# Layer two's first score weights are made from the first half of the scores, inside the program block of layer one

**Profiler page.** One profiled execution on the slowest core, in us unless ns is written; L12 is line 12 of the kernel. 1 busy time (PEld: TensorE's weight loads), 2 busy tenths in 40 slices (PEclk: granted clock), 3 DMA queues, 4 the chain that ended last, 5 costly groups with the idle time before them and its releaser, 6 DMA issues.

```text
span 1189.0 us, 14505 instructions
## 1 busy us (share of the span) xinstructions
PE 1023.1 (86%) x4822; PEld 516.1 (43%) x4822; DVE 821.6 (69%) x1389; ACT 590.2 (50%) x1204; POOL 554.0 (47%) x550
## 2 busy tenths in 40 slices
PE   4776789999983999999996899999999999788573
PEld 3454455554442555554442343444444343333131
DVE  5779889980346644443107688888988888898984
ACT  3567878860223111111136647666675766667541
POOL 0000000000120000000007889989898998999993
PEclk9685789999996999999997999999999999888888
DMA  8758888940000000000012333334333343344441
GB/s 279 233 195 285 285 290 303 316 169 1 1 1 10 1 1 1 1 1 1 18 47 80 126 109 138 126 120 142 115 130 130 124 142 118 126 133 142 138 138 37
DMA packets 64383, 141.18 MB, mean 119 GB/s; under 512 B 8744, under 2 KB 13616, under 8 KB 64304
## 3 DMA queue, kind: packets, MB, share of 16 engines
q1 hardware_dynamic: 64304, 140.22, 35.3%
HBM read 137.57 MB, written 2.62 MB: 118 GB/s over the span
## 4 chain that ended last, share of the span: by engine, by line
PE 24%; POOL 15%; issue 9%; DVE 2%; ACT 1%; POOLq 0%; ACTq 0%; DVEq 0%
PE bank L1601 9%; PE bank L697 9%; POOL z L1755 6%; POOL z L1763 3%; POOL big L1755 3%; PE bank L1571 2%; POOL big L1763 1%; PE bank L1586 1%; POOL big L1739 1%; PE bank L1577 1%; PE bank L1612 1%; DVE bank L1802 1%; POOL mst L1729 1%; PE bank L1551 1%; PE bank L1548 1%
## 5 line engine op out<-in xcount | busy, mean ns | idle before, releaser
L1755 POOL TENSOR_TENSOR z<-big 128x512 f32<-128x512 f32 x184 | 228.8, 1272 | 11.1 <-PE bank L1601 10.6
L1601 PE MATMUL bank<-z,ident 128*128 128x512 f32 x368 | 188.4, 645 | 37.0 <-DVE z L1809 30.8
L729 PE MATMUL bank<-z,big 128*128 128x388 bf16 x1024 | 171.1, 329 | 18.2 <-DVE z L798 18.2
L1713 ACT ACTIVATE bank<-big,alog 128x512 f32<-128x512 f32 x256 | 166.4, 685 | 40.1 <-DVE big L1791 24.1
L697 PE MATMUL bank<-big,z 128*128 128x512 fp8e4 x768 | 173.6, 379 | 1.0 <-PEq L705 1.0
L437 PE MATMUL bank<-big,z 128*128 128x512 fp8e4 x672 | 161.9, 387 | 0.2 <-DVE big L625 0.2
L514 ACT ACTIVATE z<-z 128x1024 f32<-128x1024 uint32 x128 | 134.7, 1054 | 40.1 <-DVE q_mem L554 39.8
L1802 DVE TENSOR_TENSOR_SCAN bank<-bank,state,z 128x512 f32<-128x512 f32 x94 | 116.7, 1282 | 40.9 <-POOL z L1755 17.5
L729 PEld LDWEIGHTS bank<-z,big 128*128 128x128 fp8e4 x1024 | 99.7, 97 | 89.4 <-DVE z L798 18.4
L625 DVE CAST big<-bank 128x1024 fp8e4<-128x1024 bf16 x96 | 117.1, 1221 | 26.0 <-PE bank L461 24.8
L1601 PEld LDWEIGHTS bank<-z,ident 128*128 128x128 f32 x368 | 72.7, 205 | 132.2 <-issue 59.0
(11 more groups left out here) (205 smaller groups left out, 1265.7 us busy)
## 6 DMA issues: line engine op xcount, KB each, us to landing
z<-in_adj_dram SPq DMA_DIRECT2D x128, 512.0 KB, 4.8
big<-bc_rows SPq DMA_DIRECT2D x256, 256.0 KB, 3.4
out_dram<-q_mem SPq DMA_DIRECT2D x8, 256.0 KB, 2.5
z<-in_L_gnn_conv_w_dram SPq DMA_DIRECT2D x1, 512.0 KB, 3.6
bc_rows<-big SPq DMA_DIRECT2D x8, 64.0 KB, 3.0
win<-in_L_gnn_w_in_dram SPq DMA_DIRECT2D x1, 256.0 KB, 2.7
wout<-in_L_gnn_w_out_dram SPq DMA_DIRECT2D x1, 128.0 KB
big<-in_L_gnn_W_dram SPq DMA_DIRECT2D x1, 64.0 KB, 1.8
```

The source lines that it names most:

```text
L729: last = nc.tensor.matmul(bank[r % 8][:, 0:ZW], at8[:, r, jb, :], z2[:, jb, 0:ZW], start=(jb == 0), stop=(jb == T - 1))
L1601: nc.tensor.matmul(Y[h][:, :], ident[:, :], w_pairs[pair(t)][h], start=first_of_chunk(t), stop=last_of_chunk(t)).then_inc(m["summed"], 1)
L1713: nc.scalar.activation(decay(t, h)[:, :], own(c)["dt"][h], ACT.Exp, scale=Aneg[:, h, n:n + 1])\
L1755: nc.gpsimd.tensor_tensor(w_pairs[pair(t)][h], own(c)["dtu"][h], bs[t % BUFS], ALU.mult)\
```

**Old kernel.**

- median of 3 runs: 1189.75 us (1189.4 to 1192.93)
- the profiled execution: 1191.09 us, its span 1189.0 us
- TensorE (PE) busy: 1023.1 us, 86% of the span
- VectorE (DVE) busy: 821.6 us, 69%
- ScalarE (ACT) busy: 590.2 us, 50%
- GpSimd (POOL) busy: 554.0 us, 47%
- layer two's matmuls (128x388), 1024 of them: 171.1 us busy, mean 329 ns
- idle on PE ahead of them: 18.2 us, ended by a DVE split

**Reference program.**

```
# layer one (L0): degree-normalised neighbour sum
adj1 = adj + eye(n);  dinv = sum(adj1, 1) ** -0.5
h = standardise_columns(x @ W.T + b)
x = layernorm(x + (dinv[:, None] * adj1 * dinv[None, :]) @ h)

# layer two (L1): softmax over neighbours
scores = x @ H_v
logits = where(adj != 0, adj * scores[None, :], -max)
e = where(adj != 0, exp(logits - max(logits, 1)), 0)
x = layernorm(x + (e / sum(e, 1)) @ x)
```

**Change tried.** The two blocks become one: what `fast_rest` did follows in `front`, without a block's end between. The shift of the exponential is now the largest score of the first four groups (the first half of the rows), reduced on GpSimd after the fifth group's normalisation factors; the range of all scores is reduced later, for the flag alone. Weights are made in three sets (groups 0 to 3, 4 and 5, 6 and 7). Scaling and splitting go by pairs of groups and are placed on VectorE and ScalarE between the ends of layer one's last groups. TensorE takes layer two's first six output rows, instead of four, group by group, begins them right behind layer one's last accumulation, and turns layer one's eighth group back after the first of them. Output row r uses bank (r + 2) mod 8 for r under 24, since layer one's last two groups occupy banks 0 and 1. The temporaries lie elsewhere, and the load of `w_in` waits until the scores are taken.

```diff
-                ytmp = [z2f[:, i * CH:(i + 1) * CH] for i in range(2)]
+                later = [z2f[:, (T // 2 + 4 * i) * ZW // 2:(T // 2 + 4 * i) * ZW // 2 + CH] for i in range(4)]
+                ytmp = later[2:4]
+                tmp_early = [later[0:2], [qf[:, 0:CH], qf[:, CH:2 * CH]]]
+                tmp_late = [[z1f[:, (2 * i + k) * CH:(2 * i + k + 1) * CH] for k in range(2)] for i in range(2)]
+                wt = st_a
+                res = qf[:, CH:2 * CH]
...
+                SETS = [(0, 4), (4, 6), (6, 8)]
+
+                def row_bank(r):
+                    return bank[(r + 2) % 8 if r < 24 else r % 8]
...
-                    pool.wait_ge(f_rng, 1)
+                        if k == NC // 2:
+                            pool.wait_ge(f_rng, 1)
+                            nc.gpsimd.partition_all_reduce(srange[:, 2:4], srange[:, 0:2], P,
+                                                           bass.bass_isa.ReduceOp.max).then_inc(f_all, 1)
+                    pool.wait_ge(f_rng, 2)
                     nc.gpsimd.partition_all_reduce(srange[:, 2:4], srange[:, 0:2], P,
                                                    bass.bass_isa.ReduceOp.max).then_inc(f_all, 1)
...
                             back(k - 1)
                         if k == NC - 1 and jb == 3:
                             back(NC - 2)
-                    back(NC - 1)
+
+                    def neighbours(r, jbs):
+                        for jb in jbs:
+                            last = nc.tensor.matmul(row_bank(r)[:, 0:ZW], at8[:, r, jb, :], z2[:, jb, 0:ZW],
+                                                    start=(jb == 0), stop=(jb == T - 1))
+                        if jb == T - 1:
+                            last.then_inc(g_mm, 1)
+
+                    pe.wait_ge(f_rd, 24)
+                    for g in range(NC):
+                        pe.wait_ge(e_z, g + 1)
+                        for r in range(6):
+                            neighbours(r, range(4 * g, 4 * g + 4))
+                        if g == 0:
+                            back(NC - 1)
                     pe.wait_ge(s_in, ALL_IN)
+                    pe.wait_ge(f_rd, T)
+                    for r in range(6, T):
+                        if r >= 8:
+                            pe.wait_ge(g_rd, bank_read(r))
+                        neighbours(r, range(T))
+
+                    pe.wait_ge(g_z, NC - 1)
+                    pe.wait_ge(g_rd, T - 7)
+                    pe_l3(0, 0, 2 * L3_EARLY)
+                    pe.wait_ge(mis_col, 1)
+                    pe.wait_ge(g_rd, T)
+                    nc.tensor.matmul(bank[7][0:1, 0:1], cs[:, 3:4], half[:, :], start=True, stop=True).then_inc(mis_tot, 1)
+                    pe_l3(0, 2 * L3_EARLY, 3 * L3_EARLY)
...
+
+                    def weight(i):
+                        lo, hi = SETS[i]
+                        if i == 0:
+                            act.wait_ge(f_sh, 1)
+                        act.wait_ge(f_sc, hi)
+                        nc.scalar.activation(wt[:, 4 * lo:4 * hi], srow[:, 4 * lo:4 * hi], ACT.Exp, bias=shift[:, 0:1])\
+                            .then_inc(f_w, 1)
+
+                    def parts(g):
+                        for i, index in ((0, first_of), (1, second_of)):
+                            for h in (g, g + 1):
+                                act.wait_ge(e_res, index(h))
+                                nc.scalar.copy(z2[:, 4 * h:4 * h + 4, i * D:(i + 1) * D], v4(tmp(h)[i])).then_inc(e_hi, 1)
+
+                    for k in range(6):
+                        turned_out(k)
                         if k >= 1:
                             norm(k - 1)
-                    norm(NC - 1)
+                    weight(0)
+                    turned_out(6)
+                    norm(5)
+                    parts(0)
+                    norm(6)
+                    parts(2)
+                    turned_out(7)
+                    weight(1)
+                    norm(7)
+                    parts(4)
+                    weight(2)
+                    parts(6)
...
                 @block.vector
                 def _(dve):
...
-                            seq(nc.vector.tensor_tensor_reduce(qf[:, 2 * D:3 * D], xs[:, r, :], hv_bc[:, :], 1.0, 0.0,
-                                                               ALU.mult, ALU.add, srow[:, r:r + 1]))
-
-                    for k in range(NC):
+                            ins = nc.vector.tensor_tensor_reduce(win[:, 0:D], xs[:, r, :], hv_bc[:, :], 1.0, 0.0,
+                                                                 ALU.mult, ALU.add, srow[:, r:r + 1])
+                            if r % 4 < 3:
+                                seq(ins)
+                            else:
+                                ins.then_inc(f_sc, 1)
+                        dve.wait_ge(f_sc, k + 1)
+
+                    def rows_in(k):
...
+
+                    def spread_of(rows):
+                        seq(nc.vector.tensor_reduce(srange[:, 0:1], srow[:, 0:rows], AX_X, ALU.max))
+                        seq(nc.vector.tensor_reduce(srange[:, 1:2], srow[:, 0:rows], AX_X, ALU.min))
+                        nc.vector.tensor_scalar(srange[:, 1:2], srange[:, 1:2], -1.0, None, ALU.mult).then_inc(f_rng, 1)
+
+                    def weight_columns(i):
+                        lo, hi = (4 * b for b in SETS[i])
+                        w0, w1 = 3 * D, 3 * D + 1
+                        dve.wait_ge(f_w, i + 1)
+                        seq(nc.vector.memset(z2[:, lo:hi, ZW - 1], 1.0))
+                        seq(nc.vector.tensor_copy(z2[:, lo:hi, w0], wt[:, lo:hi]))
+                        seq(nc.vector.tensor_tensor(wr[:, lo:hi], wt[:, lo:hi], z2[:, lo:hi, w0], ALU.subtract))
+                        seq(nc.vector.tensor_copy(z2[:, lo:hi, w1], wr[:, lo:hi]))
+                        seq(nc.vector.tensor_tensor(z2[:, lo:hi, w1 + 1], wr[:, lo:hi], z2[:, lo:hi, w1], ALU.subtract))
+
+                    def weighted(g):
+                        if g:
+                            dve.wait_ge(e_z, g)
+                        for h in (g, g + 1):
+                            nc.vector.tensor_tensor(v4(tmp(h)[0]), xs[:, 4 * h:4 * h + 4, :],
+                                                    bc(wt[:, 4 * h:4 * h + 4], 4), ALU.mult).then_inc(e_res, 1)
+
+                    def rest_of(g):
+                        for h in (g, g + 1):
+                            dve.wait_ge(e_hi, first_of(h))
+                            nc.vector.tensor_tensor(v4(tmp(h)[1]), v4(tmp(h)[0]), z2[:, 4 * h:4 * h + 4, 0:D],
+                                                    ALU.subtract).then_inc(e_res, 1)
+                        for h in (g, g + 1):
+                            dve.wait_ge(e_hi, second_of(h))
+                            nc.vector.tensor_tensor(z2[:, 4 * h:4 * h + 4, 2 * D:3 * D], v4(tmp(h)[1]),
+                                                    z2[:, 4 * h:4 * h + 4, D:2 * D], ALU.subtract).then_inc(e_z, 1)
+
+                    for k in range(6):
+                        rows_in(k)
                         if k >= 1:
                             score(k - 1)
-                    score(NC - 1)
-                    seq(nc.vector.tensor_reduce(srange[:, 0:1], srow[:, :], AX_X, ALU.max))
-                    seq(nc.vector.tensor_reduce(srange[:, 1:2], srow[:, :], AX_X, ALU.min))
-                    nc.vector.tensor_scalar(srange[:, 1:2], srange[:, 1:2], -1.0, None, ALU.mult).then_inc(f_rng, 1)
+                        if k == 4:
+                            spread_of(16)
                     dve.wait_ge(f_all, 1)
...
+                    nc.vector.tensor_scalar(shift[:, 0:1], srange[:, 2:3], -1.0, None, ALU.mult).then_inc(f_sh, 1)
+                    rows_in(6)
+                    weight_columns(0)
+                    weighted(0)
+                    score(5)
+                    rest_of(0)
+                    weighted(2)
+                    rest_of(2)
+                    rows_in(7)
+                    score(6)
+                    weight_columns(1)
+                    weighted(4)
+                    score(7)
+                    rest_of(4)
+                    weight_columns(2)
+                    weighted(6)
+                    rest_of(6)
+                    spread_of(T)
...
+                    dve.wait_ge(f_all, 2)
+                    seq(nc.vector.tensor_tensor(near[:, 0:1], srange[0:1, 2:3], srange[0:1, 3:4], ALU.add))
+                    seq(nc.vector.tensor_scalar(near[:, 1:2], near[:, 0:1], S_RANGE, None, ALU.is_le))
...
 
         front()
-        fast_rest()
         fits = nc.values_load(flag[0:1, 0:1], min_val=0, max_val=1)
```

More of the change, by code:

```diff
@@ L121, in build @@
         norm0 = sb("norm0", [P, 2])
+        shift = sb("shift", [P, 1])
+        wr = sb("wr", [P, T])
         bcol = sb("bcol", [P, 1])
@@ L213, in build @@
         f_w = sem("f_w")
+        f_sh = sem("f_sh")
+        f_sc = sem("f_sc")
         e_hi = sem("e_hi")
@@ L291, in v4 @@
```

(75 more changed lines are left out.)

**Predicted.** TensorE was taken to bound the kernel from the end of layer one to the end of layer two. Closing the border removes 20.5 us, the new wait adds 5.5: 15 us less, so 1174.5 us, range 1170 to 1179.

**Effect.** The kernel now needs 1.0% less time.

The changed kernel takes 1180.47 us in the median of 20 runs (1172.6 to 1192.39); the kernel before takes 1190.41 us in the median of its 20 runs (1188.25 to 1200.68). The ratio is 0.9898, 95% interval 0.988 to 0.9916: faster by about 12 us, 10 to 14. The two runs at 1190.28 and 1192.39 us were in a slower state of the chip and are left out of the ratio. Absolute times of it stand some 6 us later than in the trace before, because its load phase took longer, so I compare distances and not clock times.

What follows compares the result with a forecast made beforehand.

Steps and rivals of the forecast that it cites:

- What closing the border removes: Between layers one and two: TensorE's 18.2 us idle, 1.7 us of low clock and about 0.6 us of turn-back wait go, 20.5 us.
- What the new wait costs: At group 6's turn-back in layer one: ScalarE's copy behind the first exponential delays TensorE 4 to 5 us; 5.5 us in the sum.
- Later splits: In layer two: VectorE's about 17 us from group 7's turn-back to the fifth group about match 16 us of matmuls ahead.
- The clock staying low for some 40 us: Layer-one and layer-two matmuls after the new wait: twice the time each, costing 20 us, ending at 1194.5 us; slower given 0.04.
- taking 15 us off the whole time: Whole kernel: 20.5 us removed less 5.5 us added gives 15 us, so 1174.5 us.

**Why the prediction was right in its mechanism, and 3 to 6 us too low in the time.**

**The main cause of the outcome: layer two's first splits are ready before layer one's last matmul, so TensorE, which bounds both layers, does not stop between them.** It had stood idle 18.2 us there; after the change layer two's first matmul begins 0.06 us after layer one's last one begins. Put back late in the same single program block, the weights bring the idle back (15.85 us) and the time to 1190.35 us, 0.998 of the kernel before (0.995 to 1.001). The joined block alone is worth 1 to 2 us at most: from the turn-back of group 5 to layer three's first matmul 212.70 us pass in it, against 213.88 and 214.94 us in two traces of the kernel before.

**What closing the border removes** was forecast as 20.5 us: the idle, 1.7 us at half clock behind it, and 0.6 us for a turn-back that no longer waits. With ScalarE's copy of group 6 put ahead of the first exponential, so that only the gain is left, the stretch from the turn-back of group 5 to layer three's first matmul is 21.0 us shorter than before (213.88 to 192.90; 22.0 against the second trace of the kernel before). This term was right.

**What the new wait costs** was forecast as 5.5 us: 4 to 5 us because ScalarE copies group 6 out only behind the first exponential, and a little for the clock falling in that wait. Measured: the turn-back of group 6 comes 5.08 us later, the clock falls to half in 5.86 us of idle, and 1.75 us go there; together 6.8 us. Putting that copy first gave all of it back, and the kernel took 1173.6 us. The wait was right in place and close to the upper end of its size, and the whole term was 1.3 us too small. Its reason was half right. I had put it on the reduction over partitions. With the reduction left out (shift zero) 2.73 us of the 5.08 stay, because VectorE writes the shift behind group 5's rows and group 4's scores; only 2.35 us are the reduction's. The reduction itself took 6.1 us from its release, not the 3.3 us of the trace before, where GpSimd had run out of other work some 2.7 us before the release; the forecast had kept room for that, since the reduction's row before showed 5.62 us of idle that nothing explained.

**Later splits** were forecast to about match the matmuls in front of them: VectorE 17 us from group 7's turn-back to the fifth group, against 16 us of matmuls. They keep ahead: the row of layer two's 1024 matmuls has 0.0 us of idle. The 17 us were too many: VectorE had the first split of the fifth group ready 10.3 us behind the turn-back (372.33 to 382.63), 2.0 us before TensorE came to it at 384.65. TensorE was there 12.3 us behind that turn-back, so with 17 us it would have waited almost 5 us; that no wait came is luck in this step.

**The clock staying low for some 40 us**, the way to a slower kernel, did not come: granted clock 0.50 in one window of 5 us, 0.91 in the next, then 1.00.

**The step that was off is the last: taking 15 us off the whole time as if nothing else moved.** In the stretch from the turn-back of group 5 to layer three, 15 was right: 14.2 to 15.4 us by two traces of either kernel. The medians differ by 9.9 us, so the forecast of 1174.5 us (1189.75 less 15 is 1174.75) lay 6 us under the 1180.47 us measured, and its upper end of 1179 was passed by 1.5 us. The ratio of the two kernels makes the gain 12 us (10 to 14); applied to the 1189.75 us that the forecast started from, it gives 1177.6 us (1175.5 to 1179.8), 3 us above the forecast and within its range of 1170 to 1179. What is missing lies outside that stretch, in two parts. One is the load phase, up to the turn-back of group 5: it took from 326.8 to 338.3 us over seven traces, and 6.8 us more in one execution of the changed kernel than in another, which is as large as what is missing. The other is the last layer: 627.7 and 627.8 us in two traces of the changed kernel, 623.55 and 625.94 us in two of the kernel before, and 625.1 to 627.6 us in three variants. There, the last eight matmuls took 3.70 us in the one trace where the clock was up and 5.40 to 5.73 us in the six others, which is scatter; but a stretch of half clock early in that layer (12 matmuls in 3.9 us instead of 2.75; 1.6 us with the turn-back ahead of them) stands in all three traces with the early reduction and in none of the four without it. So 1.6 us of the loss go with the early reduction in these traces; that the change causes them is not shown. How much each part adds to the medians cannot be told from one or two traces of a kernel.

**What to carry to other kernels.**

Work moved ahead of a border into an engine's program order also moves whatever stands behind it: read the queue of each engine for the first thing that the bottleneck needs, and put that thing in front of the early work (here one copy of 0.57 us, worth 7 us). When a wait is named after the instruction that ended it, look what else lies in program order in front of the same signal before you pay to speed that instruction up. And price a change on the stretch that it touches, then widen the range by what the untouched parts differ between executions.

**What the runs showed of the hardware.**

GpSimd's reduction over partitions has a gap on either side of it in which the profile shows nothing. In six profiles 5.5 to 5.8 us pass from GpSimd's last instruction to a reduction that follows directly, with nothing shown in between, whether VectorE's release came at the start of that time (the changed kernel) or in the middle of it (the kernel before); ordinary arithmetic behind the early reduction starts only 7.2 to 7.6 us later. Where GpSimd had 11.4 us to wait in front of the later reduction, that one began 0.14 us after its release:

```profile
388.58 0.15 DVE L793 TENSOR_SCALAR srange<-srange 128x1 f32<-128x1 f32 x1
388.87 0.37 POOL L404 PARTITION_ALL_REDUCE srange<-srange  x1 [11.37 <-DVE srange L793]
```

With the first reduction left out, the only one left was the first call of its kind, and it too began 0.14 us after its release, behind 11.39 us of idle; so it is not that a second call finds everything prepared. Whatever fills the gap ahead of the reduction then needs no data and runs while GpSimd waits. The Trainium skill says in "GPSIMD Engine Reference", section 2.1 Instruction dispatch, that the first call to a freshly loaded GpSimd kernel pays a load of instruction memory of approximately 6 us with no visible profile instruction; by its figure, 5.95 us, the gap here would be an estimated 6 us. The trace agrees for the reduction (5.5 to 5.8 us). That such a load also stands behind the reduction, for the arithmetic that follows, is my reading of the 7.2 to 7.6 us (three traces; without that reduction the gap is not there) and was not tested by itself.

TensorE's granted clock fell to half just behind an idle of 3.51 us in the kernel without the first reduction, and 72 matmuls took 17.39 us. In the groups in front it had stayed full through idles of 0.78 to 1.05 us (1.00 in each window of 5 us from 310 to 330 us). These are the windows at the fall (busy time of PE, PEld, DVE, ACT and POOL, then PEclk, then DMA):

```profile
330.00:335.00 5.00, 1.49 (x9) 0.93 (x9) 3.13 (x19) 2.58 (x7) 1.66 (x4) 0.97 0.00 0
335.00:340.00 5.00, 5.00 (x17) 1.91 (x16) 4.57 (x21) 1.16 (x3) 1.79 (x4) 0.69 0.00 0
340.00:345.00 5.00, 5.00 (x25) 2.25 (x23) 4.70 (x13) 3.68 (x9) 0.00 (x0) 1.00 0.00 0
```

The Trainium skill states in "TensorE: Matmul & The Clock Gate", What's actually happening, that this clock has two states only, 1.2 and 2.4 GHz. The trace agrees: the windows that lie wholly in one state show 0.50 or 1.00, and values between stand only where the clock changes within a window.
